# Graph network on one core: edge keys loaded first, norms merged, mean computed feature-major

### Which function is being tuned?

```python
# layer 0: sums of the edge features at their second end, an MLP, a layer norm, a residual norm
agg = segment_sum(edge_feat, dst); y = MLP(concat([x, agg])); x = layernorm(x + layernorm(y) * gamma)
# layer 1 (per edge): the inner product of two gathered rows feeds the hidden part of the edge weights
ip1 = einsum('eum,eum->eu', p1[edge_dst], p1[edge_src]) / 3.0
w = ssp(edge_attr @ W_f1) @ W_f2 * (ssp(concat([pd0, pd0, ip1]) @ W_s1) @ W_s2)
out = irrep_linear(segment_sum(messages(w, x[edge_src]), edge_dst) + self_x) + old_x
# layer 2: mean of the neighbours, two products, relu, batch norm
mean_nb = segment_sum(x[src], dst) / maximum(deg, 1.0)[:, None]
h = batchnorm(relu(mean_nb @ W_l.T + b_l + x @ W_r.T))
# layer 3, two blocks: attention over edges, batch norm, feed-forward, batch norm; a layer norm at the end
```

### Which lines change?

Sort: the keys are loaded before `x`, whose load follows the first chunk's; the placing of the edges is cut into the first chunk's and the rest, and VectorE adds the keys of a chunk one step ahead of using its features. Norms: `apply_norm`, `add_scaled` and its `apply_norm` become one block, in which TensorE also turns the counts, ScalarE copies them out with their sums, and three stores send them to DRAM. `edge_hidden`: two tiles' products are summed by one instruction. Mean: the counts are loaded during the output stage of layer 1, the product is formed feature-major (`x` stationary, counts moving), the turned counts come from DRAM tile by tile, and weights are loaded by SyncE inside other blocks.

```diff
 sort_edges, SyncE:
+                def load_x():
+                    whole = (TILES - 1) * P
+                    sp.dma_start(k.x[:, 0:TILES - 1], ...).then_inc(k.x_loaded, 16)
+                    sp.wait_ge(x_cleared, 1)
+                    sp.dma_start(k.x[0:LAST, TILES - 1], ...).then_inc(k.x_loaded, 16)
-                over_chunks(sp, fetch)
+                over_chunks(sp, fetch, load_x)
 sort_edges, VectorE:
-                for b in range(TILES):
-                    st.done(v.scalar_tensor_tensor(rank[:, b], rank[:, b], offset[:, b:b + 1], member[:, b], ...))
-                st.done(v.tensor_reduce(slot_f[:], rank[:].rearrange("p b f -> p f b"), AX.X, ALU.add))
-                st.done(v.tensor_scalar(slot_i[:], slot_f[:], -1.0, None, ALU.add))
+                def place_edges(at):
+                    (the same three steps on the columns `at`)
+                place_edges(slice(0, CHUNK))
+                def place_others():
+                    place_edges(slice(CHUNK, EF))
+                    place_groups()
-                def fill(n):
-                    add_keys(n)
-                    use_features(n)
-                over_chunks(dve, fill, place_groups)
+                def fill(near):
+                    here, ahead = near(0), near(1)
+                    if ahead.exists():
+                        add_keys(ahead)
+                    if here.exists():
+                        use_features(here)
+                    else:
+                        place_others()
+                in_turn(dve, fill, 1, 0, SLOTS, chunks, 1)
 count_and_mlp, its end:
-        apply_norm(k, y, stats, D)
-        add_scaled(k, y, g_row)
+        first_norms(k, counts, turned, counts_out, y, stats, g_row)
+def first_norms(k, counts, turned, counts_out, y, stats, g):
+    batches = ((0, 4), (4, 8), (8, TILES))
+    ahead = (16, 26, 3 * TILES)
...
+            def _(sp):
+                for t0, t1 in batches:
+                    sp.wait_ge(by_act, a0 + 3 * t1)
+                    sp.dma_start(k.by_target_d[:, t0 * COLS:t1 * COLS], turned[:, t0:t1]...).then_inc(counts_out, 16)
+                sp.wait_ge(counts_out, 16 * (1 + len(batches)))
+            def _(pe):
+                for n in range(3 * TILES):
+                    (up to four transposes of counts into bank n % 8)
+            def _(act):
+                def drain(n):
+                    nc.scalar.activation(turned[...], k.psum[:, n % 8, 0:width(n)], ACT.Identity,
+                                         accum_out=degree[:, t, b:b + 1]).then_inc(by_act, 1)
+                for i, (t0, t1) in enumerate(batches):
+                    while n < ahead[i]:
+                        drain(n)
+                        n += 1
+                    (square root of the batch, then Identity with bias and scale on its x tiles)
+            def _(dve):
+                for n in range(TILES + 2):
+                    if n < TILES:
+                        v.scalar_tensor_tensor(y[:, n], y[:, n], mv[0][:, n, 0:1], g[:], ALU.subtract, ALU.mult)
+                    if 1 <= n <= TILES:
+                        v.scalar_tensor_tensor(k.x[:, n - 1], y[:, n - 1], root[0][:, n - 1:n], k.x[:, n - 1], ALU.mult, ALU.add)
+                    if n >= 2:
+                        v.bn_stats(stats2[:, n - 2, 0], k.x[:, n - 2])
 edge_hidden, VectorE:
-                    v.tensor_reduce(ip[n.two][:, t], prod[t % 2][:].rearrange("p m u -> p u m"), AX.X, ALU.add)
+                    v.tensor_reduce(ip[n.two][:, 2 * pair:2 * pair + 2], prod[pair][:].rearrange("p t m u -> p t u m"), AX.X, ALU.add)
 tensor_output:
+             loads=[(wo0[:], ...), (wo1[:], ...), (bo0[:], ...),
+                    (ct[:].rearrange("p t s -> p (t s)"), k.counts_d[:, :], counts_in),
+                    (columns(k.inv_d), k.inv[:], k.inv_stored)])
 mean_rows, TensorE:
-                        last = nc.tensor.matmul(k.psum[:, t % 8], ct[:, s, t * P:(t + 1) * P], k.x[:, s], ...)
+                        last = nc.tensor.matmul(k.psum[:, n % 8, 0:cw], k.x[:, s, j * P:(j + 1) * P], ct[:, s, c0:c0 + cw], ...)
 mean_rows, VectorE (all 12 banks; before, ScalarE and VectorE had 5 each):
+                    v.tensor_tensor(k.mean_t[:, j, c0:c0 + cw], k.psum[:, n % 8, 0:cw], inv_row[:, c0:c0 + cw], ALU.mult)
 mean_rows, SyncE:
+                    sp.dma_start(there(t), c[b][:]).then_inc(stored[b], 16)
+                    if t + 2 < TILES:
+                        sp.wait_ge(stored[b], turn)
+                        sp.dma_start(c[b][:], there(t + 2)).then_inc(c_in[b], 16)
 mean_layer:
-            nl = load(k, loaded_c, [(ct[:]..., k.counts_d[:, :])])
-            flip(k, TILES, (lambda t, j: ct[:, t, j * P:(j + 1) * P], TILES), ...)
-            (sum of the turned counts, maximum with 1, reciprocal)
-            next_weights.load_first()
-        n = load(k, loaded, [(wl[:], ...), (wr[:], ...), (bl[:], ...), (g[:], ...), (be[:], ...)])
-        flip(k, TILES, (lambda t, j: mean[:, t, j * P:(j + 1) * P], 4), ...)
         flip(k, TILES, (lambda t, j: k.x[:, t, j * P:(j + 1) * P], 4),
-             lambda j, w, t: xt[:, j:j + w, t * P:(t + 1) * P])
+             lambda j, w, t: xt[:, j:j + w, t * P:(t + 1) * P],
+             loads=[(wl[:], ...), (wr[:], ...), (bl[:], ...), (g[:], ...), (be[:], ...)])
-                     h, g, be, [(loaded, n)])
+                     h, g, be, [(loaded, 16 * 5)], next_weights.front_loads(0) + next_weights.back_loads(0, True))
 attention_layers:
-                                 [(w.front_in, w.n_front)])
+                                 [(w.front_in, w.n_front)], w.back_loads(1) if layer else ())
-                if layer == 0:
-                    w.load_back(1)
```

More of the change, by code:

```diff
@@ L257, in _ @@
                 st = Steps(pool, masks_ready)
+                nc.gpsimd.memset(k.x[:, TILES - 1], 0.0).then_inc(x_cleared, 1)
+                st.done(nc.gpsimd.memset(k.ones[:], 1.0))
                 st.done(nc.gpsimd.iota(group_no[:], pattern=[[1, 2 * GROUPS]], base=0, channel_multiplier=0,
@@ L806, in count_and_mlp, with sb, width @@
         k.norm_n += TILES
-        apply_norm(k, y, stats, D)
-        add_scaled(k, y, g_row)
+        turned = keep("counts_turned", [P, TILES, COLS])
+        first_norms(k, counts, turned, counts_out, y, stats, g_row)
+def first_norms(k, counts, turned, counts_out, y, stats, g):
+    nc = k.nc
+    batches = ((0, 4), (4, 8), (8, TILES))
+    ahead = (16, 26, 3 * TILES)
+    with ExitStack() as ctx:
+        def sb(name, shape):
+            return ctx.enter_context(nc.sbuf_tensor(name, shape, F32))
+        mv = [sb(f"first_mv{i}", [P, TILES, 2]) for i in range(2)]
+        root = [sb(f"first_root{i}", [P, TILES]) for i in range(2)]
+        bias = sb("first_bias", [P, TILES])
+        stats2 = sb("first_stats", [P, TILES, 1, 6])
+        degree = sb("degree", [P, TILES, 3])
+        filled, by_act = k.filled, k.by_act
+        f0, a0, r0 = k.filled_n, k.by_act_n, k.root_n
+        def width(n):
+            return min(4, TILES - n % 3 * 4) * P
         with nc.Block() as block:
@@ L811, in _ @@
             def _(sp):
-                sp.wait_ge(counts_out, 16)
+                for t0, t1 in batches:
+                    sp.wait_ge(by_act, a0 + 3 * t1)
+                    sp.dma_start(k.by_target_d[:, t0 * COLS:t1 * COLS], turned[:, t0:t1].rearrange("p t c -> p (t c)")
+                                 ).then_inc(counts_out, 16)
+                sp.wait_ge(counts_out, 16 * (1 + len(batches)))
+            @block.tensor
+            def _(pe):
+                for n in range(3 * TILES):
+                    if n >= 8:
+                        pe.wait_ge(by_act, a0 + n - 7)
+                    t = n // 3
+                    for i in range(width(n) // P):
+                        at = (n % 3 * 4 + i) * COLS + t * P
+                        last = nc.tensor.transpose(k.psum[:, n % 8, i * P:(i + 1) * P], counts[:, at:at + P], k.ident[:])
+                    last.then_inc(filled, 1)
@@ new lines, in _ @@
+            @block.scalar
+            def _(act):
+                def drain(n):
+                    act.wait_ge(filled, f0 + n + 1)
+                    t, b = n // 3, n % 3
+                    nc.scalar.activation(turned[:, t, b * BANK:b * BANK + width(n)], k.psum[:, n % 8, 0:width(n)], ACT.Identity,
+                                         accum_out=degree[:, t, b:b + 1]).then_inc(by_act, 1)
+                act.wait_ge(k.variances, r0 + 1)
+                nc.scalar.activation(root[0][:], mv[0][:, :, 1], ACT.Sqrt).then_inc(k.roots, 1)
+                n = 0
+                for i, (t0, t1) in enumerate(batches):
+                    while n < ahead[i]:
+                        drain(n)
+                        n += 1
+                    act.wait_ge(k.variances, r0 + i + 2)
+                    nc.scalar.activation(root[1][:, t0:t1], mv[1][:, t0:t1, 1], ACT.Sqrt).then_inc(k.roots, 1)
+                    act.wait_ge(k.biased, r0 + i + 2)
```

(132 more changed lines are left out.)

135 lines of the change are left out of this document (69 added, 66 removed).

### What does the profiler show before the change?

The page is one execution under the profiler, slowest core; times in us unless marked ns, Lnnn a source line. Parts: engine busy times, 40 slices in busy tenths (PEclk is TensorE's granted clock), DMA queues, the critical chain, the costliest instruction groups (busy, mean ns, idle before and its releaser), DMA issues. The chain is left out here.

```text
span 3913.9 us, 62302 instructions
## 1 busy us (share of the span) xinstructions
PE 3457.7 (88%) x17745; PEld 2356.2 (60%) x17781; DVE 2598.5 (66%) x4175; ACT 2045.9 (52%) x3827; POOL 1764.8 (45%) x1886
## 2 busy tenths in 40 slices
PE   4999659999689999699999999759799998899984
PEld 3776424445367777577777777534447774467752
DVE  7998538777869999689989998642314434134445
ACT  4887525555346666466666666311117770157731
POOL 4777755454437666588988898200000000000001
PEclk9999879999889999899999999879899999999997
DMA  6333231112247766655555555231001000000000
GB/s 160 69 58 60 34 80 45 46 46 61 89 135 219 209 208 207 169 164 157 158 162 155 160 159 157 90 110 55 0 14 54 20 14 0 22 28 21 20 1 26
DMA packets 363188, 356.53 MB, mean 91 GB/s; under 512 B 190021, under 2 KB 305089, under 8 KB 362794
## 3 DMA queue, kind: packets, MB, share of 16 engines
q1 hardware_dynamic: 279352, 172.13, 15.8%
q0 software_dynamic: 58048, 159.12, 14.8%
q10 hardware_dynamic: 25650, 23.48, 1.8%
HBM read 299.04 MB, written 55.21 MB: 91 GB/s over the span
## 5 line engine op out<-in xcount | busy, mean ns | idle before, releaser
L1812 PEld LDWEIGHTS psum<-message,scaled 128*128 128x128 f32 x1992 | 378.4, 190 | 194.8 <-issue 160.2
L1812 PE MATMUL psum<-message,scaled 128*128 128x256 f32 x1992 | 485.1, 380 | 0.0
L282 POOL DMA_INDIRECT records<-stage,index x320 | 380.0, 1188 | 137.9 <-issue 136.7
L305 PE MATMUL psum<-other_hot,attr_parts 125*96 125x512 f32 (+1 forms) x1920 | 390.8, 364 | 43.5 <-DVE other_hot L403 42.9
L1844 ACT ACTIVATE scaled<-mhot,rec_m 128x128 f32<-128x128 bf16 x1328 | 420.1, 390 | 2.2 <-POOL mhot L1774 2.2
L1774 POOL TENSOR_SCALAR mhot<-lane,rec_m 128x128 bf16<-128x128 f16 x332 | 412.0, 1241 | 11.5
L1764 POOL DMA_INDIRECT xsrc<-xs_d,rec_m x332 | 352.5, 1062 | 117.3 <-issue 53.4
L305 PEld LDWEIGHTS psum<-other_hot,attr_parts 125*96 125x96 f32 x1920 | 288.6, 165 | 145.4 <-issue 40.1
L1473 POOL DMA_INDIRECT source<-p_d,rec_h x332 | 316.4, 953 | 129.5 <-issue 103.9
L1833 ACT ACTIVATE left<-psum 128x512 f32<-128x512 f32 x332 | 198.2, 597 | 305.3 <-PE psum L1796 305.3
L2293 DVE CUSTOM_DVE_ANT_0 s<-psum,near_by 128x1280 f32<-128x1280 f32 x160 | 232.2, 1488 | 187.7 <-PE psum L2197 175.5
(11 more groups left out here) (288 smaller groups left out, 6660.6 us busy)
## 6 DMA issues: line engine op xcount, KB each, us to landing
stack<-stack_d SPq DMA_DIRECT2D x332, 128.0 KB, 3.6
stack_d<-parts SPq DMA_DIRECT2D x166, 128.0 KB
features<-in_edge_attr SPq DMA_DIRECT2D x20, 750.0 KB
near_by<-by_target_d SPq DMA_DIRECT2D x20, 640.0 KB, 4.1
w<-in_L_gnn_W SPq DMA_DIRECT2D x24, 512.0 KB, 4.3
records<-blank ACTq DMA_DIRECT2D x1, 6640.0 KB, 39.7
record<-records SPq DMA_DIRECT2D x83, 80.0 KB
rec_h<-records SPq DMA_DIRECT2D x83, 80.0 KB
```

The source lines that it names most:

```text
L282: nc.gpsimd.indirect_dma_start(k.records[:, :], bass.IndirectOffsetOnAxis(ap=index[b][:, f:f + 1], axis=0), stage[b][:, f, :], None).then_ ...
L305: mm = nc.tensor.matmul(ps_sums[:, c0:c0 + cw], parts[n.two][:, j, f], hot[f % HOTS][:, c0:c0 + cw], start=n.fixed and n.g == 0 and f == 0 ...
L1812: last = nc.tensor.matmul(by_kind[:, 0:2 + m:1 + m], scaled[t][:, 1 + m], message[t][:, 4 + m:8:3 - m], start=False, stop=t % 2 == 1 and m ...
```

### How fast was the old version?

| what | us |
|---|---|
| median of three runs | 3916.43 (3915.33 to 3916.96) |
| the profiled execution, its own time | 3915.64 |
| its span | 3913.9 |
| granted TensorE clock, mean | 0.95 |
| TensorE busy | 3457.7 (88%) |
| VectorE busy | 2598.5 (66%) |
| ScalarE busy | 2045.9 (52%) |
| GpSimd busy | 1764.8 (45%) |
| last feature matmul of the sort | ends at 463.0 |
| norms after the MLP: first aggregate to first flip of the next stage | 1045.2 to 1077.1 |
| one of the 166 additions that build the counts, the last at | 1041.6 |
| `edge_hidden`, from 1140 to 1600: TensorE busy, VectorE busy | 447.8, 438.0 |
| load of the counts for the mean, issued to first flip | 2531.2 to 2549.6 |
| 100 flips of the counts | 14.1 |
| ScalarE or VectorE copy out of one 128x512 bank | 0.60 or 0.69 |
| VectorE sum of the turned counts | 13.5 |

### What did the forecast say?

Stages run one after the other behind barriers, so their gains were added: -67 -9 -10 -2 -14 -12 +5 = -109 us, giving 3807 us, range 3786 to 3828. The mean layer was the largest term.

### Did it help?

Run time went down by 2.5%.

| what | before | after |
|---|---|---|
| median, us | 3915.88 (3915.11 to 3916.96) | 3815.92 (3815.61 to 3817.37) |
| ratio of the runs | | 0.9749, 95% interval 0.9737 to 0.9761 (the two medians alone give 0.9745) |
| profiled execution, its span | 3913.9 | 3814.3 |
| granted TensorE clock, mean | 0.95 | 0.963 |
| VectorE busy | 2598.5 | 2574.1 |

The change takes 100 us away, 2.5%, while the engines' busy times hardly move: what went was mostly time in which all of them, or all but one, waited. Where it went is read from the times at which the same instruction starts in both traces. The last column is the difference of the stage alone. A flip is the transpose of 128x128 pieces on TensorE; an aggregate is the instruction that joins the statistics of a norm.

The account below looks back on a forecast made before the run.

Parts of the forecast that it names:

- the steps before the mean's product: Mean layer: of 68 us from the load of the counts to the first product, about 1 us is left, -67 us.
- VectorE's work on the logarithms and the DRAM round trips hide under it: Mean layer: this work runs beside the product, whose 51,200 columns keep their 88 us, and adds no time.
- strongest way to be slower: Turned counts pace the mean product at over 16 us a tile, norms wait 30 us, no sort or edge gain: about 3925 us.
- the part from the product to the next products: Mean layer: weight wait (5.9 us), mean's flips (7.4) and a barrier go, weights land some 4 us behind x flips: -9 us.
- I put the first scatter at 32: Sort: with keys first and one chunk placed alone, GpSimd's scatters start at 32 us instead of 45.95, -14 us.
- The edge stage: VectorE busy 438 of 460 us; two reduces become one, 0.09 us a pair over 166 pairs, -12 us after TensorE's share.
- The norms: Less VectorE work (-4 us), but ScalarE's 30 copies (about 16 us) delay the last store of the turned counts: +5 us.
- The weight block before the second attention block: Before the second attention block: this block of weight loads goes, -10 us.
- The load of the output stage: Output stage: its small load goes, -2 us.

### Why was the prediction right, and where it missed?

The forecast was 3807 us, 109 us less; measured were 3815.92 us, 100 us less, inside the range of 3786 to 3828.

- **The main cause, as forecast: the steps before the mean's product.** In the kernel before, 68.0 us passed between the norm of layer 1 and the product of counts and node rows: the load of the counts (18.4 us), their flips and copies (14.9 us), their sum (13.5 us) and the next weights with their barriers (21.2 us), with one engine or none at work except in the flips and their copies. The forecast was -67 us. In the kernel after, the product starts at 2511.13 us, 0.04 us behind the first transfer of its block, so all of it went. With the old mean layer put back, the changed kernel took 3889.25 us: 73.3 of the 100 us are the mean layer's, to within the 2 us by which the kernel before differed from one set of runs to another. With the load of the counts alone put back into the mean stage it took 3835.89 us; the flips, the sum and the weights were not put back one by one.
- **The step that failed in the same stage: "VectorE's work on the logarithms and the DRAM round trips hide under it".** They don't. A tile of turned counts is stored, waited for (3.0 us), another is loaded into its buffer (3.8 us) and VectorE works on (3.1 us), one after the other. That is 9.9 us a tile, and ten tiles take longer than the product's 88 us. VectorE ended 6.9 us after TensorE. The prediction had named this chain as its strongest way to be slower, but only at over 16 us a tile; 9.9 against the product's 8.8 was enough to show. With four buffers instead of two the stage took 88.7 us instead of 96.7, and the kernel 3810.98 us. So the part from the product to the next products, forecast -9 us, gave -1.8 (-5.9 up to the flips of x, +4.1 behind them). The +4 us there were forecast: the weights landed 9.7 us after the first flip of x, where the flips and their barrier had taken 5.6. Only 2.4 us of it show as a wait, because the flips themselves took 7.26 us at the lower clock.
- **The step that failed in the sort: "I put the first scatter at 32".** That the start of the scatters sets the end of the sort held: GpSimd issued them back to back in both kernels, one every 1.49 us. But the first came at 38.54 us, not at 32, and the sort gave 6.0 us, not 14. The first scatter needs three things: the place (at 40.6 us before, 22.2 after), the first chunk's features (44.5 before, 37.1 after) and the blank table (42.9 before, 36.0 after). The features were the last of the three in both kernels, so the start moved by their 7.4 us and not by the 18 us of the placing. The kernel before had already shown VectorE waiting 3.9 us for them once the edges were placed, and the forecast looked at the keys' wait alone. Of the 7.4 us, 1.4 were lost again, as the second scatter took 2.59 us instead of 1.19.
- **Why the features came so late.** With loads of 125 partitions the DMA engines' busy share was 0.37 between 25 and 30 us, while the same trace shows 1.12 to 1.15 from 10 to 20 us. The Trainium skill, "DMA: Bandwidth & Descriptors", section "Why a DMA increments its semaphore by 16 and not by 1", says that a DMA is spread over the largest number of engines up to 16 that divides its slowest dimension, which for 125 is 5. Five of 16 are 0.31, so the trace agrees roughly, and cut into 112 and 13 partitions the features were there by 22.5 us instead of 37.1. That cut alone made the kernel slower, 3822.36 us, because x and later chunks then ran beside the blank table and pushed its landing from 36.0 to 44.3 us. With x and the later chunks held back until the table had landed, that was at 30.9 us, the first scatter came at 32.1 us and the kernel took 3808.18 us. The Trainium skill, "DMA: Bandwidth & Descriptors", section "Issuing engines are not separate DMA queues", says that DMAs issued from SyncE and ScalarE run on the same 16 engines. The runs agree: the table, issued from ScalarE, landed at 44.3 us with SyncE's transfers beside it and at 30.9 us without.
- **The edge stage: right.** VectorE sets its pace, and one sum for two tiles gave 13.0 us, forecast 12. With the sums taken one by one again the stage took 481.3 us instead of 466.6. Of the 0.16 us a group, 0.11 are in the distance from a sum's start to the next instruction's (2.01 to 1.90 us a group in the timelines); the rest was not taken apart. VectorE is no longer alone at the limit: from 1300 to 1400 us TensorE was busy 100.0 us (98.4 before) and VectorE 98.7 (97.8 before).
- **The norms: the size was off.** Forecast +5 us, measured +1.7 (31.9 to 33.6 us). ScalarE's 30 copies took 16 us as counted and another 6 for the reads of its accumulator behind them, 0.21 us each. They were done at 1066.9 us; the last store was issued then and landed 4.5 us later, and the next stage began at 1071.8 us.
- **The weight block before the second attention block: right,** forecast -10 us, measured -9.3 (from the norm's aggregate to the query product 14.7 to 5.4 us). The load of the output stage, forecast -2, gave -2.4.

The forecast gave 9 us too much. It had 8 us too much in the sort and 7 us behind the mean, while it put the cost of the norms 3 us too high; small differences in the other terms and in the stages it left at zero make up the rest.

### What carries over to other kernels?

Where stages end with barriers, look for stretches in which one engine works and move their loads into an earlier stage; 68 us came from one such stretch. When such a chain is laid beside another engine's work, price the whole round of it per tile (store, wait, load, work): two buffers at 9.9 us a tile didn't hide under 88 us for ten tiles, four did. And when a start waits for several things, look up in the trace which of them comes last, for only that one moves the start; here the placing ended 18 us earlier and the start moved by the 7.4 us of the features.

### What did the runs show of the hardware?

- Freeing a DMA queue can delay a transfer that is on the critical path: with the loads of 125 partitions cut into 112 and 13, the first chunk's features came 14.6 us earlier (37.1 to 22.5) and the blank table, issued from another engine at the same time, 8.3 us later (36.0 to 44.3).
- A 125-partition load that kept SyncE 20.6 us at its issue (16-byte rows, beside the blank table) took 5.6 us for its two parts once cut into 112 and 13 partitions. Not all of that was saved: a second small load between the two parts now took 5.0 us, and SyncE came to x 9.6 us earlier (23.05 to 13.48).
- TensorE's clock after a wait: after 8.9 us idle it was granted 0.50 (the 1.2 GHz level of 1.2 and 2.4) from 2608 to 2613 us and 40 flips took 7.26 us; with four buffers it had idled 0.8 us, the clock was 1.00, and the same flips took 4.56 us. In that run it then idled 5.5 us for the weights, and the clock was 0.51 from 2611 to 2615 us.
- The clock also fell where TensorE had hardly idled: in the run with the sums one by one it was 1.00 from 2495 to 2500 us, 0.83 to 2505 and 0.50 from there to 2528, with TensorE busy 13.7 of the 15 us up to 2510, and the output stage's products took 2.7 us a tile instead of 1.5. That run's times spread over 12.9 us. What brought it about stays open.
